# Convolution, batch norm, PReLU, the next layer norm and the Gram matrix as one stage by blocks of the width

### What does this kernel compute?

```python
def _L1_conv_ref(x, weight, bias, gamma, beta, alpha):   # x is the group-normed (4, 32, 32, 128)
    patches = _unfold3x3(x)                              # 3x3 over (32, 128), K = 32 * 9
    out = jnp.einsum('bklt,kcl->bclt', patches, weight)  # a weight of its own for each position l
    out = out + bias[None, :, :, None]
    mean = out.mean(axis=(0, 2, 3), keepdims=True)
    var = out.var(axis=(0, 2, 3), keepdims=True)
    out = (out - mean) * jax.lax.rsqrt(var + EPS) * gamma[None, :, None, None] + beta[None, :, None, None]
    return jnp.where(out >= 0, out, alpha[0] * out)

def _L2_attn_ref(x_e, W):
    W_masked = jnp.triu(W, k=1)
    x_e_ = jnp.einsum('bnt,st->bns', x_e, W_masked)
    logits = jnp.einsum('bnt,bmt->bnm', x_e_, x_e)
    return jnp.einsum('bnm,bmt->bnt', logits, x_e)

x = x + _L1_conv_ref(_gn(x), ...)
t = _to_tokens(x)
t = t + _L2_attn_ref(_ln_t(t), L2_attn_W)    # _ln_t: layer norm over the 128 channels of a token
```

### What was edited?

The layer norm's and the Gram matrix's work moves into `channel_conv`, which goes by blocks of the width after the moments are known. GpSimd keeps the padding there, and the remainders of the split go to VectorE, with some edge copies of them on ScalarE. The results of the convolution stay in PSUM (block 0 is copied out), without a biased copy. PReLU is written as alpha times the affine value plus (1 - alpha) times its ReLU; the part that is the same for all channels of a token, alpha times the shift, is left out of `resid` ahead of the layer norm, which takes it out anyway, and is added with the outputs (`token_shift`). For each pair of blocks ScalarE makes the ReLUs, roots, normalized tiles and transposed copies, VectorE the two sums, the statistics and the inverses, and TensorE the transposes and the Gram products, added up in bank 0 over all blocks.

```diff
-                for m in range(M):
-                    pool.wait_ge(x_high, m + 1)
-                    g.tensor_tensor(inner(x_parts.lo)[:, m], xn[:, m], inner(x_parts.hi)[:, m].bitcast(F32),
-                                    ALU.subtract).then_inc(x_low, 1)
-                for m in range(M):
-                    if m % ADD_DVE == ADD_DVE - 1:
-                        continue
-                    pool.wait_ge(parted, m + 1)
-                    r = k.resid[:, m].rearrange("p b c -> p (b c)")
-                    g.tensor_tensor(r, r, z[:, m], ALU.add).then_inc(done, 1)
...
-                def low_edges(m):
-                    dve.wait_ge(x_high, m + 1)
-                    for to, at, rows in next_edges(m, 1):
-                        v.tensor_tensor(inner(edge)[to, at], xn[rows, m], inner(x_parts.hi)[rows, m].bitcast(F32),
-                                        ALU.subtract).then_inc(edge_low, 1)
...
-                low_edges(M - 1)
-                for m in range(M):
-                    dve.wait_ge(biased, m + 1)
-                    v.bn_stats(bstat[:, m], z[:, m]).then_inc(counted, 1)
...
-                for m in range(M):
-                    dve.wait_ge(affine, m + 1)
-                    if m >= 2:
-                        dve.wait_ge(parted, m - 1)
-                    v.tensor_scalar(below[m % 2], z[:, m], 0.0, alpha, ALU.min, ALU.mult).then_inc(lower, 1)
-                    dve.wait_ge(lower, m + 1)
-                    v.scalar_tensor_tensor(z[:, m], z[:, m], 0.0, below[m % 2], ALU.max, ALU.add).then_inc(parted, 1)
-                    if m % ADD_DVE == ADD_DVE - 1:
-                        dve.wait_ge(parted, m + 1)
-                        r = k.resid[:, m].rearrange("p b c -> p (b c)")
-                        v.tensor_tensor(r, r, z[:, m], ALU.add).then_inc(done, 1)
...
-                def add_bias(m):
-                    act.wait_ge(conv_ready, m + 1)
-                    s.activation(z[:, m], ps[:, m], ACT.Identity, bias=bias[:, m:m + 1]).then_inc(biased, 1)
...
-                act.wait_ge(step, 4)
-                for m in range(M):
-                    s.activation(z[:, m], z[:, m], ACT.Identity, bias=par[:, 3:4],
-                                 scale=par[:, 2:3]).then_inc(affine, 1)
...
+    def result(m):
+        return rows_y[:, 0] if m == 0 else ps[:, m]
+    def above_of(m):
+        return above0 if m == 0 else rows_y[:, m]
+    def turned_bank(m):
+        return m + 1 if m < M - 1 else 1
+    PAIR_TILES, LAST = 2 * B, M // 2 - 1
+    of_pair = lambda p: slice(p * PAIR_TILES, p * PAIR_TILES + PAIR_TILES)
+    tiles = k.resid[:].rearrange("p m b c -> p (m b) c")
...
+            def count(m):
+                dve.wait_ge(conv_ready, m + 1)
+                v.bn_stats(bstat[:, m], ps[:, m]).then_inc(counted, 1)
+            for m in range(READ):
+                centre(m)
+            dve.wait_ge(rooted, 1)
+            v.reciprocal(stat[:, 3], stat[:, 2]).then_inc(inverted, 1)
+            dve.wait_ge(inverted, 1)
+            dve.wait_ge(padded, 9)
+            for m in range(M):
+                dve.wait_ge(centred, m + 1)
+                v.tensor_tensor(four(xn, m), four(xn, m), spread(stat[:, 3]), ALU.mult).then_inc(normed, 1)
+                if m + READ < M:
+                    centre(m + READ)
+                dve.wait_ge(x_high, m + 1)
+                v.tensor_tensor(inner(x_parts.lo)[:, m], xn[:, m], inner(x_parts.hi)[:, m].bitcast(F32),
+                                ALU.subtract).then_inc(x_low, 1)
+                if m:
+                    v.tensor_tensor(inner(edge)[96:128, m - 1], xn[downward, m], inner(x_parts.hi)[downward, m].bitcast(F32),
+                                    ALU.subtract).then_inc(edge_low_dve, 1)
+                if m >= READ:
+                    count(m - READ)
+            for m in range(M - READ, M):
+                count(m)
+            dve.wait_ge(counted, M)
+            means = bstat[:].rearrange("p m (h s) -> p m h s", h=2)[:, :, :, 1]
+            v.tensor_tensor(means, means, bias.unsqueeze(2).to_broadcast([P, M, 2]), ALU.add).then_inc(counted, 1)
+            dve.wait_ge(counted, M + 1)
+            v.bn_aggr(agg[:], bstat[:].rearrange("p m s -> p (m s)")).then_inc(counted, 1)
+            v.tensor_scalar(par[:, 5:6], alpha, -1.0, 1.0, ALU.mult, ALU.add).then_inc(step, 1)
...
+            dve.wait_ge(step, 6)
+            v.tensor_scalar(shift0[:], bias, par[:, 2:3], par[:, 3:4], ALU.mult, ALU.add).then_inc(step, 1)
+            dve.wait_ge(step, 7)
+            v.tensor_scalar(k.token_shift[:], shift0[:], alpha, None, ALU.mult).then_inc(step, 1)
+            def through_prelu(m):
+                r = k.resid[:, m].rearrange("p b c -> p (b c)")
+                dve.wait_ge(above, m + 1)
+                v.scalar_tensor_tensor(r, result(m), par[:, 4:5], r, ALU.mult, ALU.add).then_inc(added, 1)
+                dve.wait_ge(added, m + 1)
+                v.scalar_tensor_tensor(r, above_of(m), par[:, 5:6], r, ALU.mult, ALU.add).then_inc(through, 1)
+                dve.wait_ge(through, m + 1)
+                for t in range(m * B, m * B + B):
+                    v.bn_stats(parts[:, t], tiles[:, t]).then_inc(tile_counted, 1)
+            def aggregate(p):
+                for t in range(p * PAIR_TILES, p * PAIR_TILES + PAIR_TILES):
+                    dve.wait_ge(tile_counted, t + 1)
+                    v.bn_aggr(mv[:, t], parts[:, t]).then_inc(tile_agreed, 1)
+            def invert(p):
+                some = of_pair(p)
+                dve.wait_ge(tile_rooted, p + 1)
+                v.reciprocal(inv[:, some], root[:, some]).then_inc(tile_inverted, 1)
+                dve.wait_ge(tile_inverted, 2 * p + 1)
+                v.scalar_tensor_tensor(shift[:, some], mv[:, some, 0], -1.0, inv[:, some], ALU.mult,
+                                       ALU.mult).then_inc(tile_inverted, 1)
+            for p in range(LAST + 1):
+                through_prelu(2 * p)
+                if p:
+                    invert(p - 1)
+                through_prelu(2 * p + 1)
+                aggregate(p)
+            invert(LAST)
+            for t in range((M - 1) * B, TILES):
+                v.tensor_scalar(xh[:, t], tiles[:, t], mv[:, t, 0:1], inv[:, t:t + 1], ALU.subtract,
+                                ALU.mult).then_inc(tiles_dve, 1)
+            dve.wait_ge(turned, M)
+            v.tensor_copy(xT[:, (M - 1) * 512:M * 512], ps[:, turned_bank(M - 1)]).then_inc(taken_dve, 1)
+        @block.scalar
+        def _(act):
+            s = nc.scalar
+            act.wait_ge(averaged, 2)
+            s.activation(stat[:, 2], VAR, ACT.Sqrt, bias=EPS).then_inc(rooted, 1)
+            act.wait_ge(padded, 9)
+            act.wait_ge(k.late, k.late_total)
+            for m in range(M):
+                act.wait_ge(normed, m + 1)
+                s.copy(inner(x_parts.hi)[:, m], xn[:, m]).then_inc(x_high, 1)
+                if m:
+                    s.copy(inner(edge)[32:64, m - 1], xn[downward, m]).then_inc(edge_high, 1)
+                if m < M - 1:
+                    s.copy(inner(edge)[0:32, m + 1], xn[upward, m]).then_inc(edge_high, 1)
+                    act.wait_ge(x_low, m + 1)
+                    s.copy(inner(edge)[64:96, m + 1], inner(x_parts.lo)[upward, m]).then_inc(edge_low_act, 1)
+            act.wait_ge(conv_ready, 1)
+            act.wait_ge(counted, 1)
+            s.copy(rows_y[:, 0], ps[:, 0]).then_inc(kept, 1)
+            act.wait_ge(moment_avg, 1)
+            s.activation(par[:, 0:1], ps[:, 0, 8:9], ACT.Sqrt, bias=EPS).then_inc(rooted, 1)
+            act.wait_ge(step, 7)
+            def above_zero(m):
+                s.activation(above_of(m), result(m), ACT.Relu, bias=shift0[:, m:m + 1],
+                             scale=par[:, 2:3]).then_inc(above, 1)
+            def root_of(p):
+                some = of_pair(p)
+                act.wait_ge(tile_agreed, p * PAIR_TILES + PAIR_TILES)
+                s.activation(root[:, some], mv[:, some, 1], ACT.Sqrt, bias=1e-5).then_inc(tile_rooted, 1)
+            def normalize(m):
+                for t in range(m * B, m * B + B):
+                    s.activation(xh[:, t], tiles[:, t], ACT.Identity, bias=shift[:, t:t + 1],
+                                 scale=inv[:, t:t + 1]).then_inc(tiles_act, 1)
+            def take(m):
+                act.wait_ge(turned, m + 1)
+                s.copy(xT[:, m * 512:m * 512 + 512], ps[:, turned_bank(m)]).then_inc(taken_act, 1)
+            for m in range(4):
+                above_zero(m)
+            for p in range(LAST + 1):
+                root_of(p)
+                if p:
+                    take(2 * p - 1)
+                act.wait_ge(tile_inverted, 2 * p + 2)
+                normalize(2 * p)
+                if p < LAST:
+                    normalize(2 * p + 1)
+                    take(2 * p)
+                    if p < LAST - 1:
+                        above_zero(2 * p + 4)
+                        above_zero(2 * p + 5)
```

(169 more changed lines are left out.)

45 lines of the change are left out of this document (removed).

### Where does the old version spend its time?

The page is one execution under the profiler, slowest core; times in us unless marked ns, Lnnn a source line. Parts: engine busy times, 40 slices in busy tenths (PEclk is TensorE's granted clock), DMA queues, the critical chain, the costliest instruction groups (busy, mean ns, idle before and its releaser), DMA issues. The chain is left out here.

```text
span 1150.2 us, 23006 instructions
## 1 busy us (share of the span) xinstructions
PE 950.1 (83%) x7914; PEld 781.8 (68%) x7916; DVE 763.7 (66%) x1931; ACT 633.1 (55%) x1439; POOL 293.8 (26%) x372
## 2 busy tenths in 40 slices
PE   4989999959086479999926798898989677999998
PEld 3968778847074379999914467575676455777785
DVE  6035566687826864444425887878778755989997
ACT  0034544434236016555516776868868566888885
POOL 1037300032300364444348988400000000000000
PEclk9989999979577559999967799999999888999999
DMA  7024200000000102222221111000000006455440
GB/s 284 5 64 145 80 0 0 1 0 1 0 1 18 56 15 64 62 62 62 58 81 37 50 31 31 11 1 1 1 1 2 1 9 143 96 113 111 92 82 18
DMA packets 34522, 54.29 MB, mean 47 GB/s; under 512 B 5090, under 2 KB 19826, under 8 KB 33800
## 3 DMA queue, kind: packets, MB, share of 16 engines
q1 hardware_dynamic: 30088, 44.28, 14.4%
q0 software_dynamic: 4352, 8.92, 3.1%
HBM read 44.14 MB, written 9.04 MB: 46 GB/s over the span
## 5 line engine op out<-in xcount | busy, mean ns | idle before, releaser
L1896 PE MATMUL psum<-ident,f_prob 128*128 128x128 f32 x576 | 94.5, 293 | 24.4 <-DVE f_probT L2001 10.5
L1995 DVE TENSOR_REDUCE f_neg_max<-psum 128x1 f32<-128x128 f32 (+7 forms) x128 | 94.8, 746 | 16.4 <-PE psum L1882 15.3
L2088 ACT ACTIVATE f_prob<-psum,f_neg_max 128x128 f32<-128x128 f32 (+7 forms) x128 | 95.2, 745 | 19.0 <-DVE f_neg_max L1995 17.6
L1580 ACT ACTIVATE e_hid<-psum,f_b 128x512 f32<-128x512 f32 x128 | 87.5, 690 | 29.9 <-PE psum L88 28.1
L1648 DVE TENSOR_TENSOR e_weighted<-e_hid,e_gate_all 128x512 f32<-128x512 f32 x128 | 87.4, 684 | 10.9 <-DMA e_gate_all<-gate_rows 10.9
L1392 DVE TENSOR_TENSOR e_hid<-e_gate,psum 128x342 f32<-128x342 f32 x72 | 36.8, 511 | 79.5 <-ACT e_gate L1352 76.8
L1265 POOL DMA_INDIRECT e_x_in<-x_rows,e_gather_from x72 | 68.1, 946 | 80.6 <-PE psum L1286 74.6
L1896 PEld LDWEIGHTS psum<-ident,f_prob 128*128 128x128 f32 x576 | 65.6, 148 | 32.7 <-issue 16.3
L1357 ACT COPY e_hidT<-psum 128x128 f32<-128x128 f32 (+1 forms) x216 | 42.7, 271 | 54.1 <-PE psum L1300 54.1
L1781 POOL DMA_INDIRECT f_y_in<-y_rows,pair_slot x64 | 63.1, 986 | 36.2 <-POOLq L1254 18.8
L1880 PE MATMUL psum<-f_k,f_q 128*128 128x512 f32 (+3 forms) x192 | 70.2, 424 | 1.1 <-ACT f_prob L2088 1.1
(11 more groups left out here) (374 smaller groups left out, 2658.9 us busy)
## 6 DMA issues: line engine op xcount, KB each, us to landing
e_gate_all<-gate_rows SPq DMA_DIRECT2D x16, 1024.0 KB, 11.4
y_rows<-e_y_out SPq DMA_DIRECT2D x72, 64.0 KB
conv_taps<-in_taps SPq DMA_DIRECT2D x8, 448.0 KB, 9.0
b_stage<-in_w SPq DMA_DIRECT2D x4, 684.0 KB, 4.6
conv_x<-in_x_conv SPq DMA_DIRECT2D x2, 1024.0 KB, 5.9
resid<-in_x_tok SPq DMA_DIRECT2D x1, 2048.0 KB, 14.3
x_rows<-y SPq DMA_DIRECT2D x1, 2048.0 KB, 8.7
y<-in_f SPq DMA_DIRECT2D x2, 1024.0 KB, 4.9
```

What stands on the lines that cost most here:

```text
L1580: s.activation(hid[n % HID][:], ps[:, n % 4], ACT.Gelu, bias=k.f1_b[:, n:n + 1]).then_inc(hid_taken, 1)
L1896: mm = t.transpose(TR[:, place(n, kb)], prob[n % 4][:, kb * P:kb * P + P], k.ident[:])
L1995: v.tensor_reduce(neg_max[:, n:n + 1], sc(n), AX.X, ALU.max, negate=True).then_inc(max_ready, 1)
L2088: s.activation(prob[n % 4][:, 0:(n // HEADS + 1) * P], sc(n), ACT.Exp, bias=neg_max[:, n:n + 1], accum_out=total[:, n:n + 1]).then_inc(pro ...
```

### How fast was the old version?

| what | value |
|---|---|
| median of 3 runs | 1152.87 us (1149.69 to 1152.91) |
| the profiled execution | 1151.92 us, span 1150.2 us |
| busy share of the span: TensorE, VectorE, ScalarE, GpSimd | 83%, 66%, 55%, 26% |
| convolution, first matmul to the last biased result | 251.81 to 288.04 us |
| moments of the channels, from the last biased result to the first affine step | 288.04 to 291.57 us |
| affine step, PReLU, sum | 291.57 to 308.6 us |
| layer norm | 308.92 to 327.04 us |
| Gram matrix; mix; first output product | 327.35; 337.81; 339.59 us |
| a VectorE operation on 128x512: subtract, multiply, sum from PSUM | 0.68 to 0.69 us |
| a ScalarE pass over 128x512 from PSUM: with bias and scale, plain copy | 0.69, 0.57 us |
| four transposes of 128x128 in the layer norm | 1.12 us |
| 9 matmuls and 6 matmuls of a block of the convolution, from 266 us on | 2.1 and 1.4 us |

### What was expected?

The stage runs alone, so its savings move the end one for one; TensorE limits the convolution, and VectorE and ScalarE pace the fused stretch. 2 + 12 - 3 - 2 = 9 us saved gives 1144 us, range 1138 to 1150.

### What happened to the run time?

Run time went down by 0.9%.

The changed kernel takes 1140.93 us (median of 4 runs, 1139.24 to 1144.03), the kernel before 1152.14 us (median of 4, 1149.69 to 1152.91); the ratio is 0.991, 95% interval 0.989 to 0.993. That is 11.2 us less, inside the predicted range of 1138 to 1150 us and a little better than the predicted 1144 us.

What follows compares the result with a forecast made beforehand.

Steps and rivals of the forecast that it cites:

- the stage's savings move the end one for one: Whole stage, from 291.6 us on: every engine works only on it, so what it saves shortens the kernel equally.
- The convolution: First block's edge products: VectorE makes both remainders, TensorE stays the limit, the earlier start saves about 2 us.
- the first wait of 2.39 us: Convolution, first block: edge products waited 2.39 us for VectorE's edge remainders, which shared the time with GpSimd.
- The fused stretch: First affine step to the Gram's end: PReLU, layer norm and Gram matrix overlap, 34 us instead of 46, 12 saved.
- The predicted pace of 3.5 us a block: Fused stretch: VectorE needs 2.7 us, ScalarE 2.9, and they wait for each other by pairs; 28 us in all.
- The tail: End of the fused stretch: last two blocks' transposes and Gram products, 6 us at the clock of 0.50.
- The mask: Behind the Gram matrix: GpSimd's mask is no longer hidden, so the mix waits for it, about 3 us lost.
- The output products at a low clock: Output products behind the mix: a low clock may cost another 2 us.
- The strongest way to be slower: Fused stretch: ScalarE and VectorE alternate at some 5 us a block, 46 us with tail; 1156 us; slower: 0.05.
- small steps that it put at nothing: Steps on the channel's moments: lose the biased copy (0.7 us), gain three small steps; net 0.

### Why was the prediction right in direction and size, and where its steps were off?

The time fell by 11.2 us, from 1152.14 to 1140.93 us. The main cause is the stretch of PReLU, layer norm and Gram matrix, 33.55 us instead of 45.48; the convolution, 30.87 us instead of 35.50, comes second. In the traces the whole stage became 12.7 us shorter: 4.6 us in the convolution, 5.0 us because the PReLU takes two VectorE passes without GpSimd instead of three operations with it (4.5 us) and the Gram matrix ran a little faster (0.5 us, at a clock of 0.79 instead of 0.75), 7.0 us from the overlap of PReLU, layer norm and Gram matrix, less 4.3 us given back behind the Gram matrix, and 0.5 us in small steps. About two thirds of the gain needs no overlap: with the three stages one behind the other again, and the rest of the change kept, the kernel took 1144.53 us, against 1152.04 us for the kernel before in the same runs.

- **That the stage's savings move the end one for one.** The prediction took this from the windows, in which the engines work on the stage alone. It held roughly: 12.7 us in the stage, 11.2 us in the median. The code around the stage is the same in every kernel run here, but its time was not quite. What follows the stage took 802.1 and 802.2 us in the two profiles with the longest convolution and 803.5 to 804.3 us in the other five; the stage began at 240.4 to 240.7 us in the three kernels with the old convolution and at 241.7 to 244.3 us in the four with the new one. Each is a single profile, and the reason stays open.
- **The convolution, predicted 2 us, measured 4.6.** This term was mis-sized, and its reason was only a part of the truth. TensorE stayed the limit, as predicted: it was busy for all of the 30.87 us. The prediction put the first wait of 2.39 us, TensorE's for the edges of the first block, on VectorE sharing its time with GpSimd. VectorE's operations ahead of that wait were indeed 2.0 us longer beside GpSimd than without it (0.97, 1.57 and 2.27 us instead of 0.69, 0.69 and 1.40). But the order counted too: VectorE made a block's edge remainders only in the next block's turn. With that order alone changed in the kernel before, and GpSimd's work kept, the wait fell to 1.10 us and the convolution from 35.50 to 32.48 us; the kernel's time fell by 1.6 us, with an interval from 3.2 us faster to 0.3 us slower. In the changed kernel, where ScalarE also makes one of a block's two edge remainders, the sharing costs nothing any more: with the block remainders put back on GpSimd the convolution took 30.75 us. What the sharing alone cost in the old order is not shown: the run that took all arithmetic from GpSimd put three more VectorE operations of 0.69 us ahead of the same edges, and TensorE waited 2.78 us for them. The size came out low since the prediction counted only the wait and put nothing on the clock: TensorE, which paused in the middle of its first block, got to 2.4 GHz (three matmuls in 0.87 us) 12.7 us after its first matmul before, and 5.2 us after it, without a pause, in the changed kernel. Block 0 became 3.35 us shorter and block 1, which ran partly at 1.2 GHz before, 1.28 us; the later ones take 3.55 us in both.
- **The fused stretch, predicted 34 us instead of 46, measured 33.55 instead of 45.48.** The predicted pace of 3.5 us a block was 3.57 in the middle of the stretch (7.14 us a pair), with VectorE busy for 2.73 and ScalarE for 2.84 us of it, predicted 2.7 and 2.9. The tail was predicted as 6 us at a clock of 0.50. Eight blocks at 3.57 us leave 5.0 us for it, and the clock was 0.84 over the last 10.4 us of the stretch and 1.00 over the last 2.9 us: here the size was near, and the reason missed. The prediction also named only the overlap for its 12 us, though its pace already held the lighter PReLU. PReLU, layer norm and Gram matrix in line, with the PReLU in two passes, took 40.5 us; so 5.0 us need no overlap and 7.0 us are the overlap's. Within the PReLU, moving GpSimd's sums to VectorE in the old form gave 16.06 us instead of 17.35, and the form with two passes 12.85.
- **The mask, predicted to give back 3 us, measured 2.9.** The mix started 3.63 us behind the Gram matrix instead of 0.76. With the mask made earlier it started 1.02 us behind, and the kernel took 1138.21 us.
- **The output products at a low clock, predicted 2 us, measured 1.4.** They took 8.79 us instead of 7.41, and 7.41 us again once the pause ahead of them was gone.
- **The strongest way to be slower** was that ScalarE and VectorE take turns in the fused stretch at 5 us a block, so that nothing is saved there. They do wait for each other: VectorE 1.5 us a pair for ReLUs and ScalarE 1.2 to 1.4 us a pair for inverses. That made 3.57 us a block, not 5.

Against the 12.7 us of the stage the predicted sum of 9 us was 3.7 us short: 2.6 us in the convolution, 0.6 us in the output products, 0.5 us in small steps that it put at nothing. Against the median's 11.2 us it was 2.2 us short. That the sum lies nearer to the measured gain than to the stage's is luck: 1.5 us of what the stage gained did not show in the median.

### What carries over to other kernels?

Before a long in-order stage is fused for the sake of overlap, price the same stage with its parts still in line: here the lighter PReLU and the shorter convolution gave two thirds of the gain without it. When a stage in front gets shorter, look for what it hid: a mask of 0.29 us, which GpSimd makes behind a row of semaphore clears, cost 2.9 us and a low clock behind it once the Gram matrix no longer covered it. And before an operation is moved to another engine, follow what it waits for there: one subtraction a block, moved from GpSimd to VectorE in the kernel before, closed a ring of waits through TensorE, ScalarE and VectorE and made the convolution 42.39 us instead of 35.50.

### What did the runs show of the hardware that was not expected?

Moving one subtraction a block from GpSimd to VectorE, in an otherwise unchanged order, made the convolution 6.9 us longer (42.39 against 35.50 us) though VectorE was busy for 27 us of it in both. In the later blocks TensorE waited 1.4 us each for edges that VectorE made behind the moved subtraction, the subtraction waited for a block that ScalarE rounded, and ScalarE rounded it behind its copy of TensorE's last result: the ring of waits set the pace, not the engines' work.

With the block remainders put back on GpSimd in the changed kernel, a VectorE operation that began 0.67 us into one of GpSimd's ended 0.55 us behind it and took 1.57 us; one that began 0.05 us ahead of GpSimd's took its usual 0.69 us. Both read two operands in SBUF. One with an operand in PSUM took 0.68 us in the middle of GpSimd's. The Trainium skill says on the page "SBUF — State Buffer", in the section "Who interferes with whom", that a VectorE instruction with two SBUF inputs contends with a GpSimd instruction that reads SBUF, that one with at most one SBUF input outside the two-port modes does not, and that the order of issue decides who waits. The trace agrees: of the two with both inputs in SBUF only the one that began second was longer, and the one with an input in PSUM was not. It cost nothing here, since VectorE had that much time to spare: it was busy for 18.39 of the convolution's 30.75 us.
